# A new prologue for a convolution and scan kernel: the first half image is convolved among its own input jobs

**Profiler page.** How to read it: one execution, slowest core, us unless ns; L and a number is a source line. 1 busy time by engine, 2 the same in 40 slices (tenths; PEclk the granted TensorE clock), 3 DMA queues, 4 the chain that set the end, 5 groups by cost and what they waited for, 6 DMA issues and landing times.

```text
span 3136.2 us, 48541 instructions
## 1 busy us (share of the span) xinstructions
PE 2804.5 (89%) x17480; PEld 1641.1 (52%) x17480; DVE 2747.9 (88%) x3224; ACT 1894.6 (60%) x3282; POOL 1163.7 (37%) x1157
## 2 busy tenths in 40 slices
PE   4688676799999999999999999999999988876599
PEld 2343232455555555555555555555655544544377
DVE  4513999999999999999999999999999999999823
ACT  4667354667575766667575767667676745353254
POOL 3322555535363635455353435354443500000000
PEclk8899988899999999999999999999999999999899
DMA  7776787898989898999989898999989897964521
GB/s 246 265 195 177 197 229 208 238 285 257 299 241 299 245 298 253 278 275 270 283 244 302 246 306 249 294 260 280 271 254 295 232 285 202 281 190 157 189 113 66
DMA packets 420272, 764.73 MB, mean 244 GB/s; under 512 B 42049, under 2 KB 282177, under 8 KB 420033
## 3 DMA queue, kind: packets, MB, share of 16 engines
q1 hardware_dynamic: 395840, 695.55, 77.0%
q10 hardware_dynamic: 24192, 66.07, 5.3%
HBM read 521.62 MB, written 239.86 MB: 243 GB/s over the span
## 4 chain that ended last, share of the span: by engine, by line
issue 44%; POOL 32%; DVE 10%; PE 9%; DMA 2%; ACT 2%; SPq 1%; POOLq 0%; ACTq 0%; DVEq 0%
POOL ln_x L839 10%; POOL lt L834 6%; POOL ln_x L841 6%; POOL lt L835 5%; PE ps_o L574 3%; POOL ln_gt L849 3%; PE ps_x L541 2%; POOL ln_ring L844 2%; DVE hs L992 2%; DVE hs L1029 1%; DVE hs L1011 1%; PE ps_g L541 1%; PE ps_c L541 1%; DVE u_col L1024 1%; DMA xin_scratch<-xs 1%
## 5 line engine op out<-in xcount | busy, mean ns | idle before, releaser
L562 PE MATMUL ps_c<-cb,wc 128*32 128x380 f32 (+1 forms) x9216 | 842.1, 501 | 23.2 <-ACT slot L684 22.6
L834 POOL TENSOR_SCALAR lt<-mv 128x3 f32<-128x3 f32 x192 | 206.1, 1074 | 1270.9 <-DVE mv L974 1270.9
L541 PE MATMUL ps_x<-xt_x,w_in_sb 128*128 128x384 f32 x1536 | 565.9, 513 | 56.0 <-ACT xt_x L728 56.0
L574 PE MATMUL ps_o<-w_out_sb,sg 128*128 128x256 f32 x2016 | 551.1, 406 | 0.0
L541 PE MATMUL ps_g<-xt_g,w_in_sb 128*128 128x384 f32 x1440 | 511.4, 498 | 17.9 <-ACT xt_g L721 16.6
L562 PEld LDWEIGHTS ps_c<-cb,wc 128*32 128x32 f32 x9216 | 267.2, 112 | 478.1 <-issue 428.9
L574 PEld LDWEIGHTS ps_o<-w_out_sb,sg 128*128 128x128 f32 x2016 | 439.8, 258 | 70.8 <-issue 29.0
L541 PEld LDWEIGHTS ps_x<-xt_x,w_in_sb 128*128 128x128 f32 x1536 | 285.6, 195 | 324.6 <-issue 113.9
L743 ACT ACTIVATE ps_g<-ps_g,more 128x384 f32<-128x384 f32 x336 | 172.5, 552 | 382.1 <-PE ps_g L541 382.1
L721 ACT ACTIVATE xt_g<-ps_g,cols 128x384 f32<-128x384 f32 x336 | 206.8, 666 | 313.9 <-PE ps_g L535 313.7
L541 PEld LDWEIGHTS ps_g<-xt_g,w_in_sb 128*128 128x128 f32 x1440 | 259.6, 189 | 261.1 <-issue 94.0
(11 more groups left out here) (107 smaller groups left out, 3978.4 us busy)
## 6 DMA issues: line engine op xcount, KB each, us to landing
tab<-ratio_scratch SPq DMA_DIRECT2D x386, 384.0 KB, 5.1
cb<-xin_scratch SPq DMA_DIRECT2D x768, 192.0 KB, 5.4
xin_scratch<-xs SPq DMA_DIRECT2D x192, 384.0 KB, 5.8
xa<-in_x_dram SPq DMA_DIRECT2D x182, 384.0 KB, 5.0
xg<-in_x_dram SPq DMA_DIRECT2D x181, 384.0 KB, 6.1
scan_scratch<-slot SPq DMA_DIRECT2D x84, 768.0 KB, 7.9
sg<-scan_scratch SPq DMA_DIRECT2D x168, 384.0 KB, 4.3
out_dram<-xg ACTq DMA_DIRECT2D x168, 384.0 KB, 5.0
```

What stands on the lines that cost most here:

```text
L541: ins = pe.matmul(ps_t[:, j, 0:JOB], w_in_sb[:, k, first + j * P:first + (j + 1) * P], src[:, k, :], start=(k == 0), stop=(k == KH - 1))
L562: ins = pe.matmul(acc[b][WIDE * g:WIDE * (g + 1), :, lo:hi], wc[:, j, g, dw + 1, b, :], cb[e][:, g, :, lo + dw:hi + dw], start=(dw == 0), ...
L574: ins = pe.matmul(o, parts[k].rearrange("c (p i) -> c i p", i=TILES)[:, t, :], w_out_sb[:, k, :], start=False, stop=(k == KH - 1))
L834: pool.tensor_scalar(lt[:, 0, :], mv[:, :, 1], 1.0, LN_EPS, ALU.mult, ALU.add).then_inc(ln_step, 1)
```

**Starting point.**

| | before |
|---|---|
| median of three runs | 3142.84 us |
| the profiled execution | 3138.01 us, span 3136.2 us |
| TensorE (PE) busy | 2804.5 us (89%) |
| TensorE weight loads (PEld) | 1641.1 us (52%) |
| VectorE (DVE) busy | 2747.9 us (88%) |
| ScalarE (ACT) busy | 1894.6 us (60%) |
| GpSimd (POOL) busy | 1163.7 us (37%) |
| DMA traffic | 764.73 MB, mean 244 GB/s |

**Reference program.**

```python
h = layernorm(x) * ln_g + ln_b
x_in, gate = split(h @ w_in + b_in)          # 256 channels each
gate = sigmoid(gate)
u = silu(depthwise_conv3x3(x_in) + conv_b)
# four scans over the 9216 positions of an image: rows and columns, forward and backward
# scan(s): a = clip(sigmoid(a_logit)); a_pow = max(exp(t * log(a)), 1e-20)
#          cumsum(s * b / a_pow) * a_pow * c + s * d
y = 0.25 * (row_fwd + row_bwd + col_fwd + col_bwd)   # each of u
out = x + (y * gate) @ w_out + b_out
```

**Change tried.** Periods -3 to -1 are replaced by a prologue written out for itself. It has 28 x jobs instead of 36, and the convolution of unit 0 runs among the first 27 of them: chunk c is convolved in job 2c + 5 (the last one in job 26), its rows are loaded two jobs earlier, as soon as the jobs that they need are stored. In the prologue the projected job leaves PSUM by VectorE instead of ScalarE, into two alternating buffers, and the transposed input, the PSUM tile and the store semaphore alternate as well. The x jobs run 28 jobs ahead of the scans from then on, so the last 8 of them fall into period 13, which had none before. The table of ratios is computed in both half image buffers (part into the scans' buffer, part into the second channel half's) and is stored once, not twice with a wrapped end; its loads take the position modulo the length. Small inputs are loaded on two queues with a semaphore for each use, so that the first job doesn't wait for all of them. Waiting for old stores moves from between the halves of a period on ScalarE to behind its PSUM reads of the seventh step.

```diff
-def run_periods(eng, period, images, loop=True):
+def run_periods(period, images):
 
     last = 2 * images - 1
-    for n in (-3, -2):
-        period(n, n % 2, x=True)
-    period(-1, 1, x=True, conv=True)
     for n in (0, 1):
         period(n, n % 2, x=True, conv=True, scan=True)
-    for n in (2, 3):
+    for n in range(2, last - 1):
         period(n, n % 2, x=True, conv=True, scan=True, gate=True)
-    if loop:
-        with eng.Fori(2, images - 2) as pair:
-            period(2 * pair, 0, x=True, conv=True, scan=True, gate=True)
-            period(2 * pair + 1, 1, x=True, conv=True, scan=True, gate=True)
-    else:
-        for n in range(4, 2 * images - 4):
-            period(n, n % 2, x=True, conv=True, scan=True, gate=True)
-    period(last - 3, 0, x=True, conv=True, scan=True, gate=True)
-    for n in (last - 2, last - 1):
-        period(n, n % 2, conv=True, scan=True, gate=True)
+    period(last - 1, 0, conv=True, scan=True, gate=True)
     period(last, 1, scan=True, gate=True)
 
...
     JOBS = IMAGES * L // JOB
+    IMAGE_JOBS = L // JOB
+
+
+    LEAD = IMAGE_JOBS + 4
+    CONV_AT = {2 * c + 5: c for c in range(PER_UNIT - 1)}
+    CONV_AT[2 * PER_UNIT + 2] = PER_UNIT - 1
     LOG_MIN = math.log(POW_MIN)
...
-    tab_d = nc.dram_tensor("ratio_scratch", [2, KH, P, L + 2 * CH], F32, kind="Internal").ap()
+    tab_d = nc.dram_tensor("ratio_scratch", [KH, P, L], F32, kind="Internal").ap()
 
...
+        def first_xs(j):
+
+            return (xs[:, :, :, :, :].rearrange("p k a r w -> p k (a r w)"), sg[:, :, :])[j % 2]
+
+        def first_xt(j):
+
+            return (xt_x, xt_g)[j % 2]
+
+        def first_ps(j):
+
+            return (ps_x, ps_o)[j % 2]
+
+        def table(i):
+
+            whole = hs[:, :] if i < PARTS else slotf[1]
+            return whole[:, i % PARTS * TP:(i % PARTS + 1) * TP]
 
         block = ctx.enter_context(nc.Block())
...
+            def prologue():
+
+                with nc.allow_non_contiguous_dma(reason="small per-channel vectors, once"):
+                    for g in range(2):
+                        load_x(g, g % 2)
+                    sp.dma_start(ident[:, :], ident_in).then_inc(job_in, 16)
+                    sp.dma_start(w_in_sb[:, :, :], w_in.rearrange("(k p) n -> p k n", p=P)).then_inc(job_in, 16)
+                    cwv = conv_w.rearrange("a b o (j p) -> p (a b o) j", p=P)
+                    for j in range(KH):
...
+                        load_x(g, g % 2)
+                    sp.dma_start(cb_c, col(conv_b)).then_inc(taps_in, 16)
...
+                    sp.dma_start(bo, b_out.rearrange("(o d) -> o d", o=1).broadcast_to([P, D])).then_inc(rest_in, 16)
+                for j in range(LEAD):
+
+                    if j == 0:
+                        sp.wait_ge(x_turned, finished(0))
+                        load_x(4, 0)
+                    if j + 5 <= LEAD + 1:
+                        sp.wait_ge(x_turned, finished(j + 1))
+                        load_x(j + 5, (j + 5) % 2)
+                    sp.wait_ge(x_out, finished(j))
+                    sp.dma_start(xin_rows(j // IMAGE_JOBS, j % IMAGE_JOBS),
+                                 first_xs(j).rearrange("p k (a t) -> p k a t", a=2).rearrange("p k a t -> p (k a) t")
+                                 ).then_inc(first_stored[j % 2], 16)
+                    c = CONV_AT.get(j + 2)
+                    if c is not None:
+                        if c == 0:
+                            sp.wait_ge(zeros_stored, 16 * KH)
+                        last = min(2 * c + 2, IMAGE_JOBS - 1)
+                        for e in range(2):
+                            sp.wait_ge(first_stored[e], ((last - e) // 2 + 1) * 16)
+                        if c >= 2:
+                            sp.wait_ge(conv_done, plane_done(2 * (c - 2) + 1))
+                        load_rows(0, 0, c, c % 2)
+                    if 6 <= j < 6 + 2 * PARTS:
+                        i = j - 6
...
+                    if j == 6 + 2 * PARTS:
+                        sp.wait_ge(tab_stored, 2 * PARTS * 16)
+                        for k in range(2):
+                            sp.dma_start(tab[:, k, :], tab_d[0, :, k * CH:(k + 1) * CH]).then_inc(tab_loaded[k], 16)
+                    if j == LEAD - 2:
+                        sp.wait_ge(conv_done, plane_done(2 * (PER_UNIT - 2) + 1))
+                        load_rows(0, 1, 0, 0)
+                for e in range(2):
+                    sp.wait_ge(first_stored[e], LEAD // 2 * 16)
 
...
-                        if isinstance(s, int) and s == 4:
-                            wait_alone(sp, xin_stored, (image + 1) * (L // JOB) * 16 + 16)
-                        wait_alone(sp, conv_done, plane_done(2 * ((n + 1) * PER_UNIT + s) - 1))
-                        load_rows(image, 1 - par, s + 1, 1 - e)
+                    following = s == PER_UNIT - 1
+                    c = 0 if following else s + 1
+                    fresh = (par == 0) if following else (par == 1)
+                    image = (n - par) // 2 + (1 if following else par)
+                    last = min(2 * c + 2, IMAGE_JOBS - 1)
+                    if fresh and not (static and image * IMAGE_JOBS + last < LEAD):
+                        wait_alone(sp, xin_stored, xin_count(image * IMAGE_JOBS + last))
+                    wait_alone(sp, conv_done, plane_done(2 * ((n + 1) * PER_UNIT + s) - 1))
+                    load_rows(image, par if following else 1 - par, c, 1 - e)
 
                 storing = (scan or gate) and (not static or 1 <= n <= UNITS - 2)
...
+                    def load_tab(k):
+                        i = s * 2 + (2 + k)
+                        whose = par if i < 2 * PER_UNIT else 1 - par
+                        if static and n == UNITS - 1 and i >= 2 * PER_UNIT:
+                            return
+                        wait_alone(sp, scan_b, n * (2 * PER_UNIT) + (i + 1))
+                        sp.dma_start(tab[:, k, :], tab_d[whose, :, i % PER_UNIT * CH:(i % PER_UNIT + 1) * CH]
+                                     ).then_inc(tab_loaded[k], 16)
+
...
+                    if conv and s < PER_UNIT - 1 or s == PER_UNIT - 1 and (not static or n <= UNITS - 3):
                         load_conv_input(s, e)
-                    if 2 <= set_up_step(n, s) < 2 * PARTS + 2:
-                        store_ratios(set_up_step(n, s) - 2)
...
+            def prologue():
+
+                pe.wait_ge(job_in, 16 * JOB_IN)
+                pe.wait_ge(x_norm, finished(0))
+                turn(ps_g, x_tile(0, 0), x_turned)
+                pe.wait_ge(taps_in, 16 * TAPS_IN)
+                select_weights()
+                for j in range(LEAD):
+                    if j + 1 < LEAD:
+                        pe.wait_ge(x_norm, finished(j + 1))
+                        pe.wait_ge(x_evac, finished(j))
+                        turn(ps_g, x_tile(j + 1, (j + 1) % 2), x_turned)
+                    pe.wait_ge(x_evac, finished(j))
+                    if j >= 2:
+                        pe.wait_ge(x_out, finished(j - 2))
+                    project(first_ps(j), first_xt(j), 0, x_proj)
+                    c = CONV_AT.get(j)
+                    if c is not None:
+                        if c == 0:
+                            pe.wait_ge(wc_made, 1)
+                        for b in range(2):
+                            conv_plane(-1, 0, c, c % 2, b)
+
+            prologue()
+            run_periods(period, IMAGES)
...
+            def evict_first(j):
+
+                act.wait_ge(x_turned, finished(j))
+                if j >= 2:
+                    act.wait_ge(x_proj, finished(j - 2))
+                for k in range(KH):
+                    ins = act.activation(first_xt(j)[:, k, :], ps_g[:, k, 0:JOB], ACT.Identity,
+                                         bias=b_c[:, k:k + 1], scale=g_c[:, k:k + 1])
+                ins.then_inc(x_evac, 1)
+
+            def prologue():
+
+                for i in range(PARTS // 2):
+                    ratios(i)
+                norm_x(0, 0)
+                for i in range(PARTS // 2, PARTS):
+                    ratios(i)
+                act.wait_ge(job_in, 16 * JOB_IN)
+                evict_first(0)
+                norm_x(1, 1)
+                later = {0: (0, 1), 1: (2,), 2: (3,), 3: (4,), 4: (5,)}
+                for j in range(LEAD):
+                    if j + 1 < LEAD:
+                        evict_first(j + 1)
+                    c = CONV_AT.get(j - 1)
+                    if c is not None:
+                        if c == 0:
+                            act.wait_ge(taps_in, 16 * TAPS_IN)
+                            act.wait_ge(zeros_stored, 16 * KH)
+                        for b in range(2):
+                            silu(-1, 0, c, b)
+                    if c == PER_UNIT - 1:
+                        copy_rows(-1, 0, c, False)
+                    if j + 2 <= LEAD:
+                        norm_x(j + 2, j % 2)
+                    if c is not None and c < PER_UNIT - 1:
```

(136 more changed lines are left out.)

176 lines of the change are left out of this document (70 added, 106 removed).

**Effect.** Faster: a run takes 2.3% less time than it did.

| | before | after |
|---|---|---|
| median | 3143.11 us (4 runs, 3136.8 to 3145.28) | 3067.18 us (4 runs, 3066.35 to 3069.31) |
| ratio | | 0.9766, 95% interval 0.9749 to 0.9783 |
| profiled span | 3136.2 us | 3064.6 us |
| PE / DVE / ACT / POOL busy | 2804.5 / 2747.9 / 1894.6 / 1163.7 us | 2777.9 / 2777.4 / 1865.1 / 1208.1 us |
| DMA traffic | 764.73 MB | 751.36 MB |

A forecast was written before the change was run, and what follows sets the result against it. VectorE was taken to bound the kernel once scans run; the first scan would start 69 us earlier, less 14 us for jobs beside scans: net 55 us less a few of friction, 3142.8 to 3090 us, range 3060 to 3120.

The forecast's parts named there:

- The direction and the place: Ahead of the first scan: it starts 69 us earlier, near 223 us; VectorE sets the pace once scans run; faster 0.92.
- A job with a chunk: Prologue: twelve jobs with a convolution chunk take about 9.1 us each, 109 us; TensorE 4.3 plus 4.8 for the chunk.
- The plain jobs: Prologue: the other sixteen jobs, bound by hand-offs between engines rather than TensorE, take 5.5 us each, 88 us.
- The start: Beginning of the prologue: the first projection should come some 22 us in.
- The 4 us for the last SiLU and copy: End of the prologue, before the first scan: the last SiLU and copy cost about 4 us.
- What is given back: Beside scans: 8 more jobs cost VectorE 1.7 us each, 14 us in all, and a little for TensorE.
- The way to the other side: Prologue chained by stores: jobs 14 us with a chunk, others 7; first scan near 306 us, time 3170; slower 0.03.

**Why the prediction was right, and which of its steps missed.**

**The direction and the place were right.** It was forecast that the kernel waits for the first scan, that behind it VectorE sets the pace, and that an earlier first scan shortens the whole by as much, less the work that moves behind it. Measured: the first scan came at 201.2 instead of 292.4 us, 91.2 us earlier, 19.5 us were given back, and from the start of unit 15 to the end it was 321.7 us against 321.6. Where only the prologue differed, as with the twelve chunks in twelve jobs in a row or with one buffer for the transposed input, the start of unit 15 moved with the first scan to within 4 us.

**The main cause of the 76 us** is the pace of the jobs in the prologue, and what sets it free is that two jobs are under way at once: the transposed input is evicted into one buffer while the projection reads the other. With that buffer alone made single the kernel took 3113.6 us, 46.4 more than the 3067.2 of the change; with all three pairs of buffers made single 3121.6. Before the change a plain job (one without a chunk of the convolution beside it) was a ring of projection, two evictions by ScalarE and the next projection, 5.1 us at the full clock and 6.9 us on average over the first 24 jobs (26.4 to 190.8 us), with lower clocks and some waits for stores in it; after it a plain job among plain ones takes 3.7 us and TensorE is busy for over 90%. The second cause is the smaller lead, 28 jobs ahead of the first scan instead of 36: with 36 again the kernel took 3087.8 us, 20.6 more. The two multiply rather than add: eight jobs moved the first scan by 34.0 us at the new pace, and by 57.5 with single buffers (and the chunks in a row). What a second buffer for the transposed input would do in the old order was not run, so the 46.4 us are its worth in the new order only, in which the transposes stand a job ahead.

The Trainium skill, page "Perfetto Trace Analysis", section "Optimization Strategy", says that one gap which keeps coming back on the engine that should be saturated can mean that there is no room for the next tile. The traces agree here: in the kernel before, TensorE stood 1.6 us or more before the projections of its plain jobs until the eviction of the transposed input had ended, and in the changed kernel the second buffer for that tile is worth 46.4 us.

**Spreading the chunks over every second job did nothing.** The convolution of unit 0 among its own jobs was taken for part of the plan; with the twelve chunks in twelve jobs in a row the kernel took 3063.7 us, not more than the 3067.2. Once the jobs overlap TensorE has no gaps worth filling: one plain job and one with a chunk take 12.0 us side by side and 3.7 + 7.4 us in rows of their own, and the row lost 7.5 us once, where it began.

**A job with a chunk was sized too long.** It was put at 9.1 us, as the sum of 4.3 for the projection and transposes and 4.8 for two planes. Ten of the twelve took 7.4 (the first 9.5, the last 6.7), and a plain one among plain ones 3.7, so a chunk adds 3.7 us. The busy times that were added up came from a stretch partly at a lower clock; at the full clock the timeline has 2.75 us for a projection, 0.88 for the transposes and 4.05 for the 48 matmuls of two planes, and each begins before the one ahead of it has ended. The twelve jobs made 90 instead of 109 us.

**The plain jobs were estimated without a ring.** The 5.5 us each, bound by hand-offs between the engines, had no reading behind them, nor was it asked what such a job had taken before (6.9 us) and which buffer held it up. The diff lets the eviction of a transposed input wait for the projection of job j - 2 instead of j - 1, and following that wait would have said that the ring is cut. That the sum came out near, 81 us for the sixteen where 88 were forecast, is luck: the first five, with the table of ratios beside them on VectorE, still took 6 us each; beside jobs with a chunk they took 4.6.

**The start was too early by 8 us.** The first projection was put at 22 us and came at 30.0, later than the 26.4 of before, although the small inputs now come on two queues: the first half of the table of ratios stands ahead of it on ScalarE, which evicts the first transposed input only at 25.95 us. The 4 us for the last SiLU and copy were no term of their own: these ran beside the last plain job, and what the scan waited for in the end was VectorE's eviction of that job. Together: 22 + 109 + 88 + 4 = 223 was forecast and 30 + 90 + 81 = 201 measured; these 22 us are the main part of the miss from 3090 to 3067.

**What is given back was right by its mechanism and 5 us short.** 14 us were forecast for the statistics of 8 more jobs beside scans; with 36 jobs ahead again the stretch from the first scan to unit 15 was 14.6 us shorter. The rest is a new wait of VectorE where the prologue hands over to the periods. In the changed kernel:

```profile
206.97 0.43 SPq L376 DMA_DIRECT2D xa<-in_x_dram  x1
...
213.00 1.08 DVE L1058 BATCH_NORM_STATS2 bst<-xa 128x6 f32<-128x256 f32 x3 [4.98 <-DMA xa<-in_x_dram]
```

The first load of the periods is issued only after the prologue has ended, and VectorE, just become the limit, stands for 4.98 us. The kernels with 36 jobs and with one transposed input wait there too, for 7.5 and 5.0 us, and their unit 0 is as much longer (155.4 and 152.9 us against 147.9), so it belongs to the hand-over and to none of the tested parts.

**The way to the other side** was a prologue in which every job waits for the store of the one before. It did not come. Even with one buffer each for the transposed input, the PSUM tile and the stored job, VectorE's eviction waited for the projection each of the 24 times between 60 and 250 us and for no store, and the first scan came at 257.3 us and not at 306. In the kernel before, where ScalarE evicts, such waits do occur, 11.6 us of them between 60 and 178 us.

Not tried alone: a second buffer in the kernel before, storing the table once (it saves 764.73 - 751.36 = 13.4 MB of traffic, and the unit times between 2 and 12 are the same within 2.5 us), the two queues for the small inputs, and the new place of ScalarE's waits for old stores.

**What to carry to other kernels.**

Where an engine that should be saturated shows the same gap before every step, follow the ring of waits round once and count which buffer closes it; a second one there was worth 46 us here, more than eight jobs moved off the path (21 us), while a finer mixing of two kinds of work was worth nothing. An order that looks a step ahead needs its second buffers: with all of them single, and 36 jobs ahead as before, it ran slower than the plain order (3169.7 against 3138.0 us). And where the limit changes from one engine to another, look for the load that the new one needs first: it may be possible to issue it before the old stage ends, which was not tried here.

**What the runs showed of the hardware that wasn't expected.**

The granted clock of TensorE came on top of the ring of waits. In the kernel with one buffer for the transposed input a pair of jobs (one with a chunk, one without) took 14.6 us at a granted clock of 1.00 and 17.4 us at 0.79; the eight matmuls of a projection took 2.75 us in one place of this trace (199.61 us) and 4.65 us in another, below. These are mixes of TensorE's two levels, 2.4 and 1.2 GHz.

```profile
164.66 1.54 PE L559 MATMUL ps_g<-ident,xg 128*128 128x128 f32 x6 [3.79 <-ACT xg L713]
...
165.99 4.65 PE L565 MATMUL ps_o<-xt_x,w_in_sb 128*128 128x384 f32 x8
```

The engine had stood idle for 3.79 us before these transposes. But it stood idle for 3.79 us once in every such pair, in the one at 1.00 as well, so the length of the gap alone doesn't say whether the clock falls behind it. In the changed kernel, with TensorE busy for 90%, the clock was 1.00 from 60 us to the first scan. The Trainium skill, page "TensorE: Matmul & The Clock Gate", section "What's actually happening", puts it so: "the default state is throttled, and activity releases the throttle." The traces agree on the whole: the clock was 0.74 to 0.82 in stretches in which TensorE kept waiting in a ring, and 0.76 in the one job (99.5 to 113.6 us) of the kernel with its chunks in a row before whose chunk it had waited for 3.92 us. But it is no simple scale of the busy share: the kernel before had 1.00 at 20.98 of 30.90 us busy, and 0.78 at 15.18 of 24.10.
